# Second layer of a graph network: the pairs of a gathered block summed 5 ahead, 6 and 6 instead of 9, 8 and 0

**Profiler page.** One profiled execution on the slowest core, in us unless ns is written; L12 is line 12 of the kernel. 1 busy time (PEld: TensorE's weight loads), 2 busy tenths in 40 slices (PEclk: granted clock), 3 DMA queues, 4 the chain that ended last, 5 costly groups with the idle time before them and its releaser, 6 DMA issues.

```text
span 6810.8 us, 137159 instructions
## 1 busy us (share of the span) xinstructions
PE 6274.4 (92%) x36789; PEld 5441.9 (80%) x36790; DVE 3680.7 (54%) x14391; ACT 2512.3 (37%) x4891; POOL 4840.4 (71%) x4909
## 2 busy tenths in 40 slices
PE   4899999999899999799999999999999999999998
PEld 3788888888677777588888888888888888888887
DVE  7688888886233222345555555555555555555554
ACT  4677777776111111123233232323323232333323
POOL 3577777774677777477777777777777777777776
PEclk7899999999999999855555555555555555555555
DMA  6566666665888888533333333333333333333332
GB/s 191 185 220 225 226 220 218 219 226 206 300 301 294 290 306 306 193 94 94 94 94 94 94 94 94 94 95 94 94 94 94 94 95 94 94 94 94 94 94 78
DMA packets 503197, 1068.87 MB, mean 157 GB/s; under 512 B 271118, under 2 KB 363379, under 8 KB 464451
## 3 DMA queue, kind: packets, MB, share of 16 engines
q1 hardware_dynamic: 222526, 597.39, 24.0%
q0 software_dynamic: 207184, 436.93, 23.7%
q10 hardware_dynamic: 73074, 29.50, 1.6%
HBM read 764.45 MB, written 302.13 MB: 157 GB/s over the span
## 4 chain that ended last, share of the span: by engine, by line
POOL 43%; issue 14%; POOLq 0%; DMA 0%; PE 0%; DVE 0%; DVEq 0%; ACT 0%; SPq 0%; ACTq 0%
POOL g_got L2087 43%; POOLq L2083 0%; POOLq L183 0%; DMA g_idx<-idx_dram 0%; PE g_seg L2190 0%; DMA g_got<-rows_p,g_idx 0%; DMA g_x_row<-x_mid 0%; DMA out<-g_row 0%; ACT L2214 0%; DVEq L2096 0%; POOLq L2059 0%; DVE g_sums L2099 0%; SPq L193 0%; DVE g_row L2273 0%; PE g_node L2162 0%
## 5 line engine op out<-in xcount | busy, mean ns | idle before, releaser
L2087 POOL DMA_INDIRECT g_got<-rows_p,g_idx x3125 | 2959.4, 947 | 1021.1 <-issue 1021.1
L2180 PE MATMUL g_edge<-w_edge,g_attr 32*128 32x192 f32 (+2 forms) x7500 | 2360.1, 500 | 30.9 <-DMA g_attr<-in_edge_t 30.9
L2180 PEld LDWEIGHTS g_edge<-w_edge,g_attr 32*128 32x128 f32 x7500 | 2044.8, 327 | 98.3 <-issue 74.7
L2190 PEld LDWEIGHTS g_seg<-g_hot,g_msg 128*97 128x97 f32 x6250 | 1067.1, 280 | 572.8 <-DVE g_sums L2099 344.5
L2280 DVE TENSOR_TENSOR g_got<-g_got,g_edge 128x960 f32<-128x960 f32 x625 | 721.2, 1154 | 1437.8 <-DMA g_got<-rows_p,g_idx 1431.6
L2190 PE MATMUL g_seg<-g_hot,g_msg 128*97 128x32 f32 x6250 | 1143.2, 350 | 266.3 <-DVE g_sums L2099 254.0
L2225 ACT ACTIVATE g_got<-g_got 128x480 f32<-128x480 f32 x625 | 376.6, 603 | 2725.1 <-DVE g_got L2280 2725.1
L1086 POOL DMA_INDIRECT a_z_got<-g_rows,a_z_src x816 | 942.8, 1155 | 266.8 <-issue 230.3
L1042 ACT ACTIVATE blk<-a_build 128x784 bf16<-128x784 f32 x1184 | 967.4, 824 | 420.4 <-PE a_build L1037 418.4
L1437 PE MATMUL a_y<-g,blk 128*128 128x288 bf16 x7252 | 1065.3, 285 | 0.2 <-ACT blk L1042 0.2
L1086 POOL DMA_INDIRECT b_z_got<-g_rows,b_z_src x816 | 773.4, 948 | 405.5 <-issue 214.2
(11 more groups left out here) (296 smaller groups left out, 4365.4 us busy)
## 6 DMA issues: line engine op xcount, KB each, us to landing
blocks_a<-blk SPq DMA_DIRECT2D x148, 1568.0 KB
blk<-blocks_a SPq DMA_DIRECT2D x148, 1568.0 KB
g_got<-rows_p,g_idx POOLq DMA_INDIRECT x3125
g_attr<-in_edge_t SPq DMA_DIRECT2D x625, 80.0 KB, 2.1
g_rows<-g SPq DMA_DIRECT2D x48, 288.0 KB
a_z_got<-g_rows,a_z_src POOLq DMA_INDIRECT x816
b_z_got<-g_rows,b_z_src POOLq DMA_INDIRECT x816, 5.1
rows_p<-b_pre_row ACTq DMA_DIRECT2D x73, 96.0 KB
```

What stands on the lines that cost most here:

```text
L2087: pool.indirect_dma_start(got[:, k, t * pitch:t * pitch + width], None, table, bass.IndirectOffsetOnAxis(idx[:, at:at + 1], axis=0))\
L2180: i = pe.matmul(p_edge[:, RING3[k], a:b], edge[:, k, t * P:(t + 1) * P], w_edge[:, a - first:b - first], start=True, stop=True)
L2190: i = pe.matmul(p_seg[:, 0:WIN], msg[:, k, t, :], hot[:, k, t, :], start=t == 0, stop=t == TPC - 1)
```

**Timings so far.**

| | us |
|---|---|
| median of 3 runs | 6809.98 (6806.98 to 6811.84) |
| profiled execution, its own time | 6813.09 |
| its span in the trace | 6810.8 |
| second layer, first to last dense matmul | 1735 to 2835 |
| second layer, TensorE busy (of 1100) | 1048.05 |
| second layer, GpSimd's gathers, busy (of 1100) | 769.40 |
| second layer, VectorE busy (of 1100) | 322.26 |
| second layer, ScalarE busy (of 1100) | 168.08 |
| TensorE's granted clock there | 1.00 |

**Computes.**

```python
x = x + _L0_gnn_ref(h, W0, b0, W1, b1, W2, b2, src, dst)   # DEPTH = 2
...
for i in range(depth):
    h_self = x @ W1[i] + b1[i]
    h_nb = x @ W0[i] + b0[i]
    agg = jax.ops.segment_sum(h_nb[edge_src], edge_dst, num_segments=n)
    x = jnp.concatenate([h_self, agg], axis=-1) @ W2[i] + b2[i]
    x = x / jnp.std(x, axis=-1, ddof=1, keepdims=True)
```

**Change tried.** The 17 pairs of a gathered block were summed nine in step 0, eight in step 1, none in step 2, ten dense matmuls apart. Now the first five are summed in step 2 of the block ahead (behind the dense matmuls 46, 56, 66, 76 and 86), and six each in steps 0 and 1 (behind 3, 19, 35, 51, 67 and 84). VectorE makes the tables of the five early pairs (`next_pairs`) at the end of its `step`, and `z_relative` (destinations relative to the block) moves there too. The first gathered block has its five early pairs in the dense step that precedes the first body.

```diff
--- before.py
+++ after.py
@@ -39,7 +39,10 @@
 ZT = 34
 ZP = ZT // 2
 ZE = ZT * P
-ZRUN, ZRUN2 = (8, 8, 1), (9, 8, 0)
+ZRUN = (8, 8, 1)
+
+AHEAD, ZSTEP = 5, 6
+Z_AT, AHEAD_AT = (3, 19, 35, 51, 67, 84), (46, 56, 66, 76, 86)
 NBODY = NZ // 2
 G0 = NZ // 2
 NG = ND // 2
@@ -47,7 +50,7 @@
 HR = ND + 1
 ZROUNDS = (E - 1) // ZE + 1
 PADS = ZE
-assert NBODY * 6 + 2 == ND and sum(ZRUN) == ZP
+assert NBODY * 6 + 2 == ND and sum(ZRUN) == ZP and AHEAD + 2 * ZSTEP == ZP
 TERMS, TSLOTS, OWN = 4, 4, 3
 XR = 3
 KT = E // P // 125
@@ -1605,9 +1608,15 @@
                                     rebuild(r, d, q, r * (ND * PARTS) + d * PARTS + q)
 
                 def runs(z):
-
-                    first = sum(ZRUN2[0:z[2]])
-                    return list(range(first, first + ZRUN2[z[2]]))
+                    if z is None or z[2] == 2:
+                        return []
+                    return list(range(AHEAD + ZSTEP * z[2], AHEAD + ZSTEP * (z[2] + 1)))
+
+                def follower(z, chain):
+                    if z is None:
+                        return None if chain else 0
+                    after = 2 * z[0] + z[1] + 1
+                    return after if z[2] == 2 and after < NZ else None
 
                 @block.sync
                 def _(sp):
@@ -1745,11 +1754,19 @@
 
                     def step(r, i, u, dense, chain, z):
                         at = r * NZ + (2 * z[0] + z[1]) if z else None
-                        if z and z[2] == 0:
-                            z_relative(r, at, 2 * z[0] + z[1], z[0], z[1])
-                        for j in runs(z) if z else []:
+                        for j in runs(z):
                             z_pair(at, j)
+
+                        def next_pairs():
+                            after = follower(z, chain)
+                            if after is None:
+                                return
+                            z_relative(r, r * NZ + after, after, after // 2, after % 2)
+                            for j in range(AHEAD):
+                                z_pair(r * NZ + after, j)
+
                         if not chain:
+                            next_pairs()
                             return
 
                         n, v = r * ND + 2 * i + u, 1 - u
@@ -1899,8 +1918,10 @@
                                 turn(r, i, u)
                             if chain and a == 82:
                                 make_table(r, i, u)
-                            if z and a % 10 == 9 and a // 10 < ZRUN2[z[2]]:
-                                z_pair(at, runs(z)[a // 10])
+                            if runs(z) and a in Z_AT:
+                                z_pair(at, runs(z)[Z_AT.index(a)])
+                            if after is not None and a in AHEAD_AT:
+                                z_pair(r * NZ + after, AHEAD_AT.index(a))
                             if z and z[2] == 2 and a == 74:
                                 z_turn(at)
                             if z and z[2] == 2 and a == 92:
```

**Outcome.** The edit hardly moved the run time (+0.46%).

The changed kernel takes 6843.63 us (median of 5 runs, 6840.57 to 6843.87), the kernel before in the same comparison 6809.98 us (5 runs): the ratio is 1.0046, with a 95% interval of 1.0036 to 1.0057. It is slower by 34 us, where 6811 us was forecast and 6828 us was the upper end.

A forecast was written before the change was run, and what follows sets the result against it. TensorE's own work was taken as about 42.4 of 44.5 us a block in the second layer. Minus 50.5 us gather waits, plus 50 table waits, plus 1 to 3 early gathers gave 6811 us, 8 in 10 within 6793 to 6828.

The forecast's parts named there:

- The gather waits go: Second layer: spreading the sums lowers the needed lead of the gathers; nearly all 50.5 us of TensorE's tile waits go.
- A new wait at dense position 46: Last dense step: first early table comes behind VectorE's whole chain, so TensorE stands some 2.1 us at 23 of 24 blocks.
- The size of that wait: Position 46 reached 5.8 us after the start, table ready at 7.8 to 8.2: 2.1 to 2.3 us, 48 to 53 in all.
- The slower way that the prediction named: Second layer: gather waits stay beside the new table waits, 6830 us; chance of slower by over 0.2% was 0.19.

The follow-up runs named there:

- the stand cut to about 1.7 us a block: Changed kernel with TensorE's five early pairs behind dense matmuls 56, 64, 72, 80 and 88, not 46 to 86; 6789.16 us, ratio 0.9971.

**Why the prediction was wrong.**

The prediction said that one wait would be swapped for another of the same size: 50.5 us of waits for gathered tiles against 48 to 53 us of waits for the early one-hot tables, 6811 us in all. Measured were 6843.6 us, 34 us above the kernel before (6810.0 us). The new wait is the cause: TensorE stood 67.7 us in the second layer for one-hot tables that VectorE makes too late, and its clock fell behind half of these stands, which the forecast had put at nothing.

- **The gather waits go: right.** They fell from 50.5 us in 77 waits to 0.3 us in one. With nine and eight pairs in two steps TensorE took one every 1.47 us, against the 2.5 us a pair that GpSimd needs, and none in the third. Now six a step come about 2.2 us apart, the early five still 1.47 us, and the sums are spread over all three steps, so the ring covers the difference. Part of this is the new stand itself, which gives the gathers time: with the stand gone, by earlier tables or by later sums, 7.5 and 6.8 us of gather waits came back.
- **A new wait at dense position 46, because VectorE makes the early tables only behind its chain: right, and it is the main cause.** TensorE stood 67.7 us in 24 waits. With the tables made one step earlier and nothing else altered the kernel took 6759.3 us, 84 us less than the changed kernel; with TensorE's early products moved behind dense matmuls 70 to 94 instead, 6762.3 us.
- **The size of that wait: this step failed, 2.1 to 2.3 us a block forecast, 2.9 us measured** (66.8 us over 23 stands; the other wait was 0.9 us). Two terms were mis-sized. The forecast counted 5.8 us from the start of VectorE's chain to position 46, but TensorE starts the step before that chain does. In the step looked at, 60 dense matmuls in a row began at 2051.26 us; 47 of them lie ahead of the first early pair, so 13 belong to the step before and the step began near 2052.85, against 2053.31 for the chain. TensorE went idle 5.46 us behind the chain's start, 0.3 us sooner than forecast. And the forecast let the product start as soon as its table was ready, taking 0.23 us for a table: the table lasted 0.29 us, to 2061.18, and the product started at 2061.62, 0.44 us after it. Together 0.8 us a block, some 18 us.
- **The clock: this term was missing.** The forecast took idle time as the whole price of a stand. The granted clock fell to half, 1.2 GHz, behind 12 of the 23 stands for 3 to 4 us, so that ten dense matmuls took 2.60 us and not 1.39. From one gathered block to the next it was 46.2 to 47.0 us where the clock fell (12 intervals, mean 46.55), and 44.8 to 45.2 us where neither that nor a wait for `b_row` came in (6 intervals, mean 44.94). The stands in the first were 0.15 us longer, so a fall cost about 1.5 us, and 12 of them about 18 us. With the stand cut to about 1.7 us a block (38.6 us in all, 6789.2 us for the kernel) the clock never fell and TensorE's busy time was 19.1 us less than in the changed kernel. The kernel before had one such fall, behind its longest gather wait, 2.19 us.
- **Waits for `b_row`: also missing, 6 us.** Five waits of about 1.2 us at the transpose, in a later step than the stand. They were gone with the shorter stand, and 1.9 us of them were there with the early tables. All five lay in intervals in which the clock did not fall. In all five VectorE had waited 4.9 to 5.7 us for ScalarE's first square root, and ScalarE's queue was issuing transfers in that time, the last of them ending 0.15 us ahead of the root. In one of them (VectorE's request is the first row; `ACTq` is ScalarE's queue):

```profile
2071.76 0.18 DVE L1791 BATCH_NORM_AGGREGATE b_mv<-b_stat 128x2 f32<-128x6 f32 x1 [0.18 <-issue]
2071.89 0.33 ACTq L2005 DMA_DIRECT2D rows_p<-b_z_pre  x1
2072.33 1.70 ACTq L1957 DMA_DIRECT2D b_y_in<-y_rows  x1
...
2076.73 0.49 ACTq L1967 DMA_DIRECT2D b_z_x<-in_x  x1
2077.36 0.20 ACT L2021 ACTIVATE b_std<-b_mv 128x1 f32<-128x1 f32 x1 [5.58 <-issue]
```

  Why this reached TensorE in five blocks and not in the others, and whether moving these transfers would end it, no run tried.
- **The slower way that the prediction named**, gather waits that stay beside the new ones, did not come: the time went up while they fell to 0.3 us.

The sum in the layer: idle for tables less idle for tiles, 67.7 - 50.5 = 17.2; waits for `b_row`, 5.7 (6.1, and 0.4 before); more busy time, 8.7 (1057.1 - 1048.4); 31.6 us, against 31.0 measured. The busy time rose by 8.7 us and not by the 18 us of the falls because the kernel before had an extra cost of its own there: 1048.4 us against 1038 us where TensorE hardly waits. Before each of its 77 waits the pipelined matmul ahead runs out, and the profile books that as busy: a dense matmul lasts 0.286 us by itself but the next one starts 0.122 us behind it, so 0.16 times 77 is 12 us (an estimate from those two durations; no run varied it alone). So the waits for tiles had cost about 60 us by this estimate, more than the 50.5 us that they showed. The kernel with early tables bears it out: its layer was 51.7 us shorter than before (1048.6 against 1100.3) with 7.5 us of gather waits still in it. The changed kernel won those 60 us and paid them back one and a half times.

The page "TensorE: Matmul & The Clock Gate" of the Trainium skill, in its part on the clock gate, says that the clock gate has two levels, 1.2 and 2.4 GHz, chosen by how busy the engine has been of late, and that the watching runs free of the program. The trace agrees with the levels (0.50 and 1.00 in the stretches above), and a free-running watch would fit that of two stands of 2.73 us one was followed by the fall and the other not; no run here shows the watch itself.

**What to carry to other kernels.**

When work is moved earlier on one engine, move what it needs at least as early on the engine that makes it: here the sums went a step ahead, their tables went behind the longest chain of that step, and the same change with the tables one step earlier was 0.7% faster than the kernel before, not 0.5% slower. To price a stand of TensorE, add to the idle time the matmul that runs out ahead of it and the dense matmuls at half clock behind it, and count from when TensorE starts a step, not from when another engine does.

**What the runs showed of the hardware that was not expected.**

- TensorE's granted clock fell to half behind a single stand in full work, but not each time: in 12 of 23 intervals with stands of 2.7 to 3.2 us (of two stands of 2.73 us one was followed by a fall and the other not), and in none of 23 with stands of 1.5 to 2.0 us. In the kernel before it fell once, behind a wait of 2.19 us that two others (0.23 and 0.67 us) had shortly preceded.
- From the end of VectorE's table to the start of the TensorE matmul that waits for it 0.44 us passed (2061.18 to 2061.62).
- VectorE's tables overlap: one by itself lasts 0.29 us, and seven in a row took 1.62 us, so that one starts every 0.22 us.
- GpSimd's indirect gathers came one every 1.25 us (0.94 us busy, 0.30 us between two): 816 of them in 1020 us when nothing held them up. With the early tables they set the pace of this layer: 34 gathers are 42.5 us a block, its blocks came 42.6 us apart on the mean, and TensorE's own work is 42.2 us a block.
